# Graph gather from a table of three bf16 parts, summed by bf16 one-hot products

## The diff under test

Each row of the table becomes three bf16 parts (first, second, last third) whose sum is the fp32 number: ScalarE rounds the scaled row to bf16, VectorE takes the remainder, ScalarE rounds that, and GpSimd or VectorE takes the last remainder. A row of the table has 1536 bytes in place of 1024. The one-hot of the targets is bf16, and every tile of edges is summed by three bf16 matmuls in place of one fp32 product (two instructions). There are four message buffers of six kilobytes of row parts per partition in place of eight of four; the look-ahead of the gathers is four groups as before.

```diff
-        self.h_table = dram("h_table", [ROWS, D])
+        self.h_table = dram("h_table", [ROWS, 3 * D], BF16)
...
+                    def cut(j):
+                        i = turns[j]
+                        if i < LATE:
+                            act.wait_ge(raw_kept, i + 1)
+                        else:
+                            act.wait_ge(h_done, i + 1)
+                        after(act, third_out[j % NB], 16 * (j // NB))
+                        for k in range(tiles_of(i)):
+                            last = nc.scalar.activation(third[j % NB][:, k, first], (raw[i] if i < LATE else h_ps[i % NH])[:, k, :], ACT.Copy, scale=self.dinv[:, 2 * i + k:2 * i + k + 1])
+                        last.then_inc(first_ready, 1)
+
+                    def cut_again(j):
+                        w = tiles_of(turns[j])
+                        act.wait_ge(left_ready, j + 1)
+                        nc.scalar.copy(third[j % NB][:, 0:w, second], left[j % NR][:, 0:w, :]).then_inc(second_ready, 1)
...
+                    def over(j):
+                        i = turns[j]
+                        dve.wait_ge(first_ready, j + 1)
+                        if j >= NR:
+                            whole(dve, j - NR)
+                        for k in range(tiles_of(i)):
+                            last = nc.vector.scalar_tensor_tensor(left[j % NR][:, k, :], (raw[i] if i < LATE else h_ps[i % NH])[:, k, :],
+                                                                  self.dinv[:, 2 * i + k:2 * i + k + 1], third[j % NB][:, k, first], ALU.mult, ALU.subtract)
+                        last.then_inc(left_ready, 1)
+
+                    def rest(j):
+                        if by_pool(j):
+                            return
+                        w = tiles_of(turns[j])
+                        dve.wait_ge(second_ready, j + 1)
+                        nc.vector.tensor_tensor(third[j % NB][:, 0:w, last_third], left[j % NR][:, 0:w, :], third[j % NB][:, 0:w, second], ALU.subtract).then_inc(dve_third, 1)
...
-            msg = [self.XN[:, i * GE * D:(i + 1) * GE * D].rearrange("p (c d) -> p c d", d=D) for i in range(NB)]
-            hot = [s.sb(f"hot{i}", [P, GE, P]) for i in range(NH // 2)]
+            msg = [self.XN[:, i * GE * W3:(i + 1) * GE * W3].bitcast(BF16).rearrange("p (c d) -> p c d", d=3 * D) for i in range(NM)]
+            hot = [s.sb(f"hot{i}", [P, P, GE], BF16) for i in range(OWN)]
...
-                        b = g % NB
-                        after(pool, summed, g - NG + 1)
+                        b = g % NM
+                        after(pool, summed, g - NM + 1)
...
-                        nc.vector.tensor_tensor(hot[b % NH][:, :, :], self.dst_lo[:, ds(GE * g, GE)].unsqueeze(2).broadcast_to([P, GE, P]),
-                                                self.iota[:, :].unsqueeze(1).broadcast_to([P, GE, P]), ALU.is_equal).then_inc(hot_ready, 1)
+                        nc.vector.tensor_tensor(hot[b % NH][:, :, :], self.dst_lo[:, ds(GE * g, GE)].unsqueeze(1).broadcast_to([P, P, GE]),
+                                                self.iota_8[:, :, 0:GE], ALU.is_equal).then_inc(hot_ready, 1)
...
                         for c in range(n):
-                            last = nc.tensor.matmul(acc[b % NA][:, :], hot[b % NH][:, c, :], msg[b][:, c, :], start=(c == 0), stop=(c == n - 1))
+                            for i in range(3):
+                                last = nc.tensor.matmul(acc[b % NA][:, :], hot[b % NH][:, :, c], msg[b % NM][:, c, i * D:(i + 1) * D],
+                                                        start=(c == 0 and i == 0), stop=(c == n - 1 and i == 2))
                         last.then_inc(summed, 1)
```

More of the change, by code:

```diff
@@ L350, in front_stage @@
         NH = 4
-        NS = 4
+        NR = 4
+        NB = 9
         PAIRS = T // 2
@@ L355, in front_stage @@
         LATE = NE - NH
-        early = list(range(LATE, NE)) + list(range(LATE))
+        turns = list(range(LATE, NE)) + [i for m in range(LATE) for i in (NE + m, m)] + list(range(NE + LATE, PAIRS + 1))
+        by_pool = lambda j: turns[j] < NE
+        so_far = lambda j, pool: sum(by_pool(m) == pool for m in range(j + 1))
+        tiles_of = lambda i: min(2, T - 2 * i)
         XC = 7
@@ L383, in front_stage @@
             hi_hot = [piece(HIGH * HE // 2).bitcast(BF16).rearrange("p (c n k) -> p c n k", c=HE // 2, k=2) for _ in range(2)]
-            hs = [piece(2 * D).rearrange("p (k d) -> p k d", d=D) for _ in range(NS)]
-            raw = [piece(2 * D).rearrange("p (k d) -> p k d", d=D) for _ in range(NE)]
+            left = [hot.rearrange("p c n k -> p (c n k)").bitcast(F32)[:, 0:2 * D].rearrange("p (k d) -> p k d", d=D) for hot in lo_hot + hi_hot]
+            raw = [piece(2 * D).rearrange("p (k d) -> p k d", d=D) for _ in range(LATE)]
             xn = [piece(D) for _ in range(2)]
+            third = [piece(3 * D).bitcast(BF16).rearrange("p (k d) -> p k d", d=3 * D) for _ in range(5)]
+            third += [s.sb(f"third{i}", [P, 2, 3 * D], BF16) for i in range(NB - len(third))]
+            first, second, last_third = slice(0, D), slice(D, 2 * D), slice(2 * D, 3 * D)
             deg1 = s.sb("deg1", [P, T])
@@ L400, in front_stage, with whole @@
             names = """consts_in edges_in rows_in src_in x_in w_in zero_ready zeroed cols reach_ready reach_out reach_in hot_ready hot_used
-                deg_chain spread_ready halves_ready deg_done inv_ready stats_ready var_ready sd_ready rstd_ready shift_ready xn_ready turned_ready xt_kept h_done raw_kept raw_ready hs_ready"""
+                deg_chain spread_ready halves_ready deg_done inv_ready stats_ready var_ready sd_ready rstd_ready shift_ready xn_ready turned_ready xt_kept h_done raw_kept first_ready left_ready second_ready pool_third dve_third"""
             (consts_in, edges_in, rows_in, src_in, x_in, w_in, zero_ready, zeroed, cols, reach_ready, reach_out, reach_in, hot_ready, hot_used,
              deg_chain, spread_ready, halves_ready, deg_done, inv_ready, stats_ready, var_ready, sd_ready, rstd_ready, shift_ready, xn_ready, turned_ready, xt_kept, h_done,
-             raw_kept, raw_ready, hs_ready) = [s.sem(n) for n in names.split()]
-            hs_out = s.sems("hs_out", NS)
-            raw_out = s.sem("raw_out")
+             raw_kept, first_ready, left_ready, second_ready, pool_third, dve_third) = [s.sem(n) for n in names.split()]
+            third_out = s.sems("third_out", NB)
+            def whole(eng, j):
+                eng.wait_ge(pool_third if by_pool(j) else dve_third, so_far(j, by_pool(j)))
             with nc.Block() as block:
@@ L430, in _ @@
                             n += 1
[L432 to L452, removed]
+                    for j, i in enumerate(turns):
+                        w = tiles_of(i)
+                        whole(sp, j)
+                        sp.dma_start(self.h_table[2 * P * i:2 * P * i + w * P, :].rearrange("(k p) d -> p k d", p=P), third[j % NB][:, 0:w, :]).then_inc(third_out[j % NB], 16)
+                    for b in range(NB):
+                        sp.wait_ge(third_out[b], 16 * ((PAIRS + 1 - b + NB - 1) // NB))
                     sp.wait_ge(zeroed, 16 * n)
@@ L475, in _ @@
                     paired(pool, lambda i, p, h: scales(i, p), NX)
-                    paired(pool, lambda i, p, h: scales(NX + i, p), AHEAD)
+                    def rest(j):
+                        w = tiles_of(turns[j])
+                        pool.wait_ge(second_ready, j + 1)
+                        nc.gpsimd.tensor_tensor(third[j % NB][:, 0:w, last_third], left[j % NR][:, 0:w, :], third[j % NB][:, 0:w, second], ALU.subtract).then_inc(pool_third, 1)
+                    for i in range(2):
+                        scales(NX + 2 * i, 0)
+                        scales(NX + 2 * i + 1, 1)
+                    for j in range(NH):
+                        rest(j)
+                    for i in range(2, AHEAD // 2):
+                        scales(NX + 2 * i, 0)
+                        scales(NX + 2 * i + 1, 1)
+                        rest(NH + 2 * i - 3)
+                    scales(T - 1, 0)
+                    for j in range(NH + 2 * (AHEAD // 2) - 4, PAIRS + 1):
+                        if by_pool(j):
+                            rest(j)
                     pool.wait_ge(reach_ready, 2)
@@ L498, in keep, with begin @@
                         nc.scalar.copy(raw[j][:, :, :], h_ps[j % NH][:, :, :]).then_inc(raw_kept, 1)
[L500 to L507, removed]
+                    def cut(j):
[12 more added lines that the diff above has]
+                        nc.scalar.copy(third[j % NB][:, 0:w, second], left[j % NR][:, 0:w, :]).then_inc(second_ready, 1)
+                    def begin(i, p, h):
                         apply(i, p)
@@ L513, in _ @@
                     nc.scalar.activation(warm[:, :], self.one, ACT.Sqrt)
-                    paired(act, first, S)
+                    paired(act, begin, S)
                     for i in range(S, NX):
```

(87 more changed lines are left out.)

## The computation

```python
xn = _layernorm(x, axis=-1)
h = xn @ W
deg = segment_sum(ones_like(dst), dst)
deg_inv_sqrt = where(deg > 0, rsqrt(maximum(deg, 1)), 0.0)
msgs = h[src] * (deg_inv_sqrt[src] * deg_inv_sqrt[dst])[:, None]
out = segment_sum(msgs, dst)
x = x + out + linear_attention(xn) ...
```

## The kernel as it stood

| | before |
|---|---|
| time, median of 3 | 2755.2 us |
| profiled execution, its own time | 2746.84 us |
| its span | 2745.1 us |
| PE busy | 2262.2 us (82%) |
| DVE busy | 1443.3 us (53%) |
| ACT busy | 862.0 us (31%) |
| POOL busy | 1580.3 us (58%) |
| moved by DMA | 227.40 MB |

### One profiled run, no edit

One profiled execution on the slowest core, in us unless ns is written; L12 is line 12 of the kernel. 1 busy time (PEld: TensorE's weight loads), 2 busy tenths in 40 slices (PEclk: granted clock), 3 DMA queues, 4 the chain that ended last, 5 costly groups with the idle time before them and its releaser, 6 DMA issues. The chain is left out here.

```text
span 2745.1 us, 48424 instructions
## 1 busy us (share of the span) xinstructions
PE 2262.2 (82%) x13041; PEld 1907.7 (69%) x13042; DVE 1443.3 (53%) x4028; ACT 862.0 (31%) x2513; POOL 1580.3 (58%) x2089
## 2 busy tenths in 40 slices
PE   6966767677767666655889999999999999996898
PEld 5744555555545544443869999978888999995798
DVE  8754444434444444344842222258876777776211
ACT  2511222221111111111623333347763344342333
POOL 4666666666666666765036555458855555551232
PEclk9987887877878876776589999999999999997999
DMA  5232332322333333333323334333221111111121
GB/s 158 94 101 87 88 91 87 91 86 84 89 91 92 89 92 90 94 88 82 121 79 106 106 121 138 103 92 95 86 77 41 44 42 46 44 42 62 30 37 30
DMA packets 138623, 227.40 MB, mean 83 GB/s; under 512 B 26652, under 2 KB 99057, under 8 KB 138547
## 3 DMA queue, kind: packets, MB, share of 16 engines
q0 software_dynamic: 56240, 142.70, 18.3%
q1 hardware_dynamic: 81186, 82.10, 9.0%
q10 hardware_dynamic: 1120, 1.71, 0.2%
HBM read 175.10 MB, written 51.30 MB: 82 GB/s over the span
## 5 line engine op out<-in xcount | busy, mean ns | idle before, releaser
L945 POOL DMA_INDIRECT all_XN<-h_table,l_srcI x782 | 778.6, 996 | 370.1 <-issue 218.9
L1152 PE MATMUL gcn_acc<-all_XN,gcn_hot 128*128 128x256 f32 x796 | 258.1, 480 | 119.3 <-DVE all_X L1037 56.7
L1152 PE MATMUL gcn_acc<-all_XN 128*128 128x256 f32 x768 | 248.5, 478 | 104.6 <-DMA all_XN<-h_table,l_srcI 46.8
L1152 PEld LDWEIGHTS gcn_acc<-all_XN,gcn_hot 128*128 128x128 f32 x796 | 181.1, 239 | 180.1 <-issue 74.9
L1152 PEld LDWEIGHTS gcn_acc<-all_XN 128*128 128x128 f32 x768 | 173.3, 237 | 160.0 <-issue 63.8
L879 ACT COPY gcn_seen_sb<-gcn_seen 128x392 f32<-128x392 f32 x98 | 47.5, 484 | 590.4 <-remote 479.4
L1846 ACT ACTIVATE moe_hidden<-moe_hid_ps,moe_b 128x128 f32<-128x128 f32 x420 | 131.2, 363 | 283.2 <-PE moe_hid_ps L1927 273.4
L1037 DVE SCALAR_TENSOR_TENSOR all_X<-gcn_acc,all_XN,all_X 128x256 f32 x392 | 170.9, 476 | 81.3 <-remote 47.8
L1927 PEld LDWEIGHTS moe_hid_ps<-moe_xst,held_held 128*128 128x128 f32 x1680 | 204.5, 193 | 11.5 <-issue 6.9
L1927 PE MATMUL moe_hid_ps<-moe_xst,held_held 128*128 128x128 f32 x1680 | 207.6, 277 | 1.9 <-DVE moe_xst L1867 1.9
L1045 DVE COPY_PREDICATED gcn_last_seen<-gcn_seen_sb,gcn_seen 128x392 f32<-128x392 int32 x98 | 57.8, 590 | 273.5 <-issue 141.7
(11 more groups left out here) (430 smaller groups left out, 4715.2 us busy)
## 6 DMA issues: line engine op xcount, KB each, us to landing
held_held<-in_e_w SPq DMA_DIRECT2D x32, 512.0 KB
slots_out<-moe_y SPq DMA_DIRECT2D x105, 128.0 KB
all_XN<-h_table,l_srcI POOLq DMA_INDIRECT x782
all_X<-in_x SPq DMA_DIRECT2D x7, 896.0 KB, 11.4
rows_table<-all_XN SPq DMA_DIRECT2D x7, 896.0 KB, 4.2
z_table<-held_held SPq DMA_DIRECT2D x49, 128.0 KB
x_table<-all_XN SPq DMA_DIRECT2D x49, 128.0 KB, 1.7
out<-all_X SPq DMA_DIRECT2D x49, 128.0 KB
```

The costliest lines, as they stand in the source:

```text
L945: nc.gpsimd.indirect_dma_start(msg[b][:, c, :], None, self.h_table, bass.IndirectOffsetOnAxis(self.srcI[:, GE * g + c:GE * g + c + 1], 0)) ...
L1152: last = nc.tensor.matmul(acc[b % NA][:, :], hot[b % NH][:, c, :], msg[b][:, c, :], start=(c == 0), stop=(c == n - 1))
```

## A guess before measuring

The prediction took GpSimd's gather issues plus its pauses for late sums to bound the gather stage. Sum: 2755 - 75 (pauses) + 15 (longer issues) + 20 (front) = 2715 us, range 2655 to 2825 us.

## Measured

New time over old: 1.0108, so slower.

The changed kernel takes 2777.7 us, the median of 10 runs (2768.8 to 2785.1), against 2747.9 us of the kernel before on the same chip (10 runs, 2733.5 to 2756.4). The ratio is 1.0108, 95% interval 1.0085 to 1.0131. The profiled execution has a span of 2770.7 us, 25.6 us more than before.

A forecast was written before the change was run, and what follows sets the result against it.

The forecast's parts named there:

- the pauses halve, -75 us: Gather stage: GpSimd's 145 us of waiting for a group four back to be summed would halve, saving 75 us.
- the ring: Gather stage: GpSimd may gather only four groups ahead, then waits until the group four back is summed; 145 us of pauses.
- A tile falls from 0.65 to 0.35-0.4 us of TensorE, 200 us go: Gather stage sums: three bf16 matmuls replace two fp32 instructions per tile, removing some 200 us of TensorE work.
- VectorE's one-hot: Gather stage: VectorE's building of the one-hot would drop from 0.69 us to about 0.35 us in bf16.
- TensorE waits for rows that land many microseconds after they were issued: Last third of the gather stage: TensorE itself waits for late-landing gathered rows, 55.8 us in 200.
- 15 us given back to longer issues: Gather stage: gathers with 1.5 times the bytes would lengthen GpSimd's issues, costing 15 us.
- the rival in which the bytes of the gathers set the pace of the ring (2860 us): Gather stage: DMA is the true server, each gather 0.22 us longer, stage up to 110 us more; slower overall given 0.31.
- DMA's share: Gather stage: with 1.5 times the bytes per gather, DMA's share would go from 0.31 to about 0.46.
- The front pays 20 us for ScalarE's extra work: Before the first gather: second copies and all 25 pairs on ScalarE add about 28 us of work, 20 us showing.
- The stage's balance: Gather stage: 1142 us split into 978 us of issues at best and some 160 us of long gathers and pauses.

## Afterwards

### Why the prediction was wrong

The forecast was 2715 us and faster (0.62); the kernel takes 2777.7 us against 2747.9, a ratio of 1.0108 (1.0085 to 1.0131). The main cause is the longer front: the first gather is issued at 169.9 us in place of 140.7 us, 29.2 us later. The gather stage lasted 1144.3 us against 1142.8 us. With the second cut and the remainders left out, the first gather came at 150.6 us and the kernel took 1.0027 of the time before (1.0006 to 1.0048), so some 22 of the 30 us went with them (14 to 31 us by the intervals; that run was on another chip, and its profile, from its slowest execution, has a longer stage and shows no gain). The other 9.9 us of the front weren't taken apart; all first cuts are still on ScalarE there, and the stores are larger.

**The step that failed: "the pauses halve, -75 us".** GpSimd's pauses in the gather stage were to shrink from 145 us because a group would be summed sooner. They grew to 169.8 us. So the stage, which was to give 60 us in all, gave none, and the front took 29.2 us. The forecast took the sum for a large part of the ring that GpSimd waits on. It is a small one: a group's sum lasted 2.64 us on average before and 2.32 us after, in a ring of four groups of 5.84 us, 23.4 us in all. What is long in that ring is the time between the end of TensorE's work and the moment at which others go on. After the change, at 1183 us in the trace, TensorE's timeline and then ScalarE's read:

```profile
1182.79 0.63 PE L1207 MATMUL gcn_acc<-all_XN,gcn_hot 128*128 128x256 bf16 x2
1183.21 0.94 PE L1215 MATMUL gcn_seen<-gcn_hi_hot,gcn_lo_hot 128*128 128x49 bf16 x8
1186.16 2.75 PE L1207 MATMUL gcn_acc<-all_XN,gcn_hot 128*128 128x256 bf16 x12 [2.00 <-DMA all_XN<-h_table,l_srcI]
...
1192.32 0.27 PE L1207 MATMUL gcn_acc<-all_XN,gcn_hot 128*128 128x256 bf16 x1 [0.72 <-issue]
1194.41 0.37 PE L1207 MATMUL gcn_acc<-all_XN,gcn_hot 128*128 128x256 bf16 x1 [1.82 <-issue]
...
1196.51 1.23 PE L1207 MATMUL gcn_acc<-all_XN,gcn_hot 128*128 128x256 bf16 x5 [0.78 <-issue]
```

```profile
1196.65 0.49 ACT L933 COPY gcn_seen_sb<-gcn_seen 128x392 f32<-128x392 f32 x1 [18.35 <-remote]
```

ScalarE had been idle for 18.35 us and needed only the product that ended at 1184.15 us; it began 12.5 us after that end. VectorE, idle 10.26 us in the same time, went on behind it. This is one of the longest: over the 98 copies of the stage the median is 5.25 us (5.0 us before the change). The semaphore records of both traces say the same: GpSimd's pauses end 0.1 to 0.3 us after a sum's update, while the sum itself had ended 8.5 us (before) and 9.1 us (after) earlier in the median of the pauses over 1 us. So a shorter product changes neither end of that time.

TensorE is held up in the same stretch. From 1191.6 to 1196.5 us it takes the products of its next sum one or two at a time, with idle time between them for which no releaser is seen; its next five products at 1196.51, ScalarE's copy at 1196.65 and GpSimd's next gather at 1196.80 us come together. Whether one thing holds them all isn't shown.

**What does set the pace of the stage.** GpSimd's own issues are 759.9 + 214.6 = 974.5 us of the 1144.3 us, 4.97 of 5.84 us a group, and the change leaves them as they are. The rest are pauses. The lateness behind them hangs on the gathers too. With one gather for each group in place of four, and all the work of TensorE, ScalarE and VectorE kept, the stage fell from 1144.3 to 556.1 us, and the kernel to 2193.0 us (ratio 0.7949). There GpSimd's waits are for TensorE, which is busy 525.8 of the 556 us, and a sum's update comes 0.01 us after its end. The same copy on ScalarE starts 0.12 us after its product in the median; in the place shown it is 0.19 us (TensorE's timeline, then ScalarE's; ScalarE was idle for 1.39 us, waiting for it):

```profile
408.32 0.92 PE L1215 MATMUL gcn_seen<-gcn_hi_hot,gcn_lo_hot 128*128 128x49 bf16 x8
```

```profile
409.43 0.48 ACT L933 COPY gcn_seen_sb<-gcn_seen 128x392 f32<-128x392 f32 x1 [1.39 <-PE gcn_seen L1215]
```

With one product a tile in place of three, the sums fell by 221 us and the stage by just 13.4 us (ratio 1.0076 against 1.0108, on other chips). With a look-ahead of eight groups in place of four, the kernel before took 1.0042 of its time, and the pauses 166.1 us. So neither TensorE's work nor the depth of the queue holds the stage. The sums have four accumulators in all these runs, and TensorE waits for VectorE to empty them (65.6 us on one row of its weight loads after the change); whether more of them would let the stage absorb the late releases wasn't tried. What in the gathers makes the others go on late stays open, and so does what the stage would take without that lateness, as fewer gathers took away both it and GpSimd's issues.

**"A tile falls from 0.65 to 0.35-0.4 us of TensorE, 200 us go."** The size was off too: the sums fell from 506.6 to 407.4 us, 0.52 us a tile, 99 us in all. The granted clock fell with the work, from 0.81 to 0.76 between 500 and 800 us, as TensorE had more gaps at the same pace of gathers. Both are means of stretches at its two levels, 1.2 and 2.4 GHz. One bf16 product took 331 to 354 ns on average; where the gathers were fewer and the clock was 0.97, it took 280 ns, and a tile 0.39 us (227.6 us for 590 tiles), inside the forecast. So by these two runs the rest of the 200 us went to the lower clock. By the Trainium skill ("TensorE: Matmul & The Clock Gate", The HAM clock gate), the array is throttled by default and activity releases it. The clocks here agree: 0.76 with TensorE busy 204.50 of 300 us, 0.81 with 216.55, and 0.97 with 525.8 of 556 us. VectorE's one-hot came to 0.42 us where 0.35 us was forecast.

**"TensorE waits for rows that land many microseconds after they were issued."** Misread. In the transfers' records the rows of a group have landed about 2.4 us (before) and 2.7 to 3.0 us (after) behind the start of the group's last issue; what was late was the issue. The Trainium skill ("DMA: Bandwidth & Descriptors", Anatomy of one DMA) gives 2.0 us and the bytes over 436 GB/s; for 128 rows of 1536 bytes, 0.2 MB, that makes an estimate of 2.45 us. The trace is 0.25 to 0.55 us above it.

**"15 us given back to longer issues", and the rival in which the bytes of the gathers set the pace of the ring (2860 us).** Both missed. The issues became shorter, 972 ns on average against 996. With rows of 1024 bytes in the changed kernel, the stage took 1146.6 us against 1144.3 us with 1536. The rival's sum was off as well: 110 us of the stage and 20 us of the front on 2755 us make 2885, and its 2860 us lay outside the stated range. DMA's share did go to 0.46, as forecast, and it cost nothing in the stage.

**"The front pays 20 us for ScalarE's extra work."** Right in sign, too small by 9 us, and by another way. ScalarE's work alone isn't the end of the front: it is busy 9.82 of the 15 us from 145 to 160. Each pair goes ScalarE, VectorE, ScalarE, then GpSimd or VectorE, 3.07 us for two pairs at the end, and VectorE is full (14.58 of 15 us). The table's last store so landed at 164.4 us in place of 139.3 us, 25.0 us of the 29.2. The other 4.2 us are GpSimd's trip with the bounds of the groups through HBM, which begins behind the last of its remainders, at 157.95 us in place of 127.85 us, and landed at 168.5 us; before, it had landed ahead of the last store.

**The stage's balance.** Gathers that ran long (39 us) and pauses (145 us) were said to be the 160 us between the 978 us of bare issues and the stage; they make 184 us. The 978 us charge 0.30 us of issue to all 782 gathers, 235 us, where the trace has 218.9 us ahead of 717 of them. This isn't what the forecast failed by.

With this front and a stage that stays, the sum from the time of ten runs would have been 2747.9 + 29.2 = 2777.1 us.

### What to carry to other kernels

Before you count a faster product as a gain, find what paces the stage: take the issuing engine's busy time plus its gap per issue, here 4.97 of 5.84 us a group, and only the rest is open to be won. Then ask whether that rest moves with the work you remove; one run with fewer gathers or a cut product answers it. When an earlier stage gets a longer chain of work over several engines, follow each pair to the last landing: the fullest engine sets the end, and here VectorE, not ScalarE, was full. Look also at what stands behind a helper's work in its own program, and at what else the next stage waits for: a few remainders on GpSimd held back a trip through HBM that doesn't depend on them, but the stores were late as well, so the trip's place cost only 4.2 us. (The trip ahead of the remainders wasn't tried.)

### What the runs showed of the hardware

- While GpSimd issues indirect gathers of 128 rows every 1.25 us, other engines go on late after TensorE's work: 12.5 us in the place shown. With one gather for every 2.84 us it was 0.19 us in such a place. The medians over the 98 copies are 5.25 us and 0.12 us. ScalarE's waits without a visible releaser for this one copy were 471.8 us in the stage before and 551.6 us after, and none stands among its largest in the run with one gather a group. ScalarE's and VectorE's own updates came about 0.01 us after their ends in both. The Trainium skill ("TensorE: Matmul & The Clock Gate", The cost: per-tile semaphore tail) puts some 26 ns on each increment of a semaphore behind a matmul. Delays as short as that are seen in the run with few gathers (0.01 us from a sum's end to its update), but not in the stage with all of them, where the measurement decides. Which part of the gathers does it (their issue, their descriptors, their packets) isn't settled; bytes per row are not it, since 1024 and 1536 bytes gave the same.
- TensorE also stalls in its own instructions: its weight loads of the sums waited 175.0 us for no visible reason in the stage after, 138.7 us before and 30.2 us with a quarter of the gathers, in a stage half as long.
- The granted clock fell when work was taken from TensorE while the pace stayed (0.81 to 0.76), so part of the saving in its cycles never showed in its busy time: a tile's sum took 0.52 us of TensorE in the stage after and 0.39 us where the clock was 0.97.
